# The second layer's experts: scatters inside the slots' block, and the three norms ahead of routing as one pipeline of four-tile groups

**Profile.** How to read it: one execution, slowest core, us unless ns; L and a number is a source line. 1 busy time by engine, 2 the same in 40 slices (tenths; PEclk the granted TensorE clock), 3 DMA queues, 4 the chain that set the end, 5 groups by cost and what they waited for, 6 DMA issues and landing times. The chain is left out here.

```text
span 2525.3 us, 34541 instructions
## 1 busy us (share of the span) xinstructions
PE 1939.4 (77%) x12096; PEld 1431.6 (57%) x12096; DVE 1284.4 (51%) x2448; ACT 774.5 (31%) x1844; POOL 302.1 (12%) x468
## 2 busy tenths in 40 slices
PE   5698799967999954099999995899850399994635
PEld 3476555543334444099999983788730288883512
DVE  5887222234777664022222225777738535436467
ACT  2466111112333321023323222666610033331343
POOL 0222011110111001411111104012210000000000
PEclk9799799988999976599999997999975699997766
DMA  2100100000000021667877743000000112210100
GB/s 82 63 2 2 38 0 0 0 0 5 1 0 0 1 82 53 238 256 292 312 293 305 301 188 91 12 1 2 1 1 0 55 51 84 76 43 6 35 0 34
DMA packets 48100, 189.81 MB, mean 75 GB/s; under 512 B 5747, under 2 KB 31707, under 8 KB 36844
## 3 DMA queue, kind: packets, MB, share of 16 engines
q0 software_dynamic: 14304, 131.08, 13.7%
q1 hardware_dynamic: 33684, 57.23, 6.5%
HBM read 171.72 MB, written 16.58 MB: 75 GB/s over the span
## 5 line engine op out<-in xcount | busy, mean ns | idle before, releaser
L1984 PEld LDWEIGHTS bank<-weights_b,expert_weights 128*128 128x128 f32 x2496 | 326.5, 193 | 16.0 <-issue 1.5
L1984 PE MATMUL bank<-weights_b,expert_weights 128*128 128x128 f32 x2496 | 331.3, 276 | 1.1 <-ACT weights_b L2015 1.1
L2044 DVE TENSOR_TENSOR weights_b<-weights_b,bank 128x128 f32<-128x128 f32 x312 | 89.5, 287 | 357.5 <-ACT weights_b L2026 354.5
L2026 ACT ACTIVATE weights_b<-bank 128x128 f32<-128x128 f32 x312 | 86.6, 278 | 293.8 <-PE bank L1984 290.4
L1149 PE MATMUL bank<-xn_feat,weights_b 128*128 x320 | 148.4, 607 | 4.1 <-DVEq L1283 4.1
L1994 PE MATMUL bank<-xn_feat,weights_b 128*128 128x256 f32 x416 | 126.5, 386 | 7.9 <-DVE weights_b L2044 7.6
L1173 DVE TENSOR_TENSOR hidden<-silu,bank 128x512 f32<-128x512 f32 x40 | 27.5, 687 | 157.6 <-ACT silu L1167 156.6
L1149 PEld LDWEIGHTS bank<-xn_feat,weights_b 128*128 128x128 f32 x320 | 62.2, 196 | 67.5 <-issue 65.4
L2326 ACT ACTIVATE p_l<-p_l,least_l 128x154 f32<-128x154 f32 x256 | 82.1, 409 | 56.3 <-DVE least_l L2365 56.3
L1416 PE MATMUL bank<-xn_feat,weights_a 128*128 128x512 f32 x192 | 92.5, 605 | 5.7 <-DVE slot_attn L1538 5.7
L267 PE MATMUL bank<-ident,xn_tok 128*128 128x128 f32 x128 | 22.7, 360 | 86.9 <-DVE xn_tok L244 86.9
(11 more groups left out here) (476 smaller groups left out, 4189.5 us busy)
## 6 DMA issues: line engine op xcount, KB each, us to landing
weights_b<-in_L_gates SPq DMA_DIRECT2D x8, 2048.0 KB, 8.0
sorted_x<-weights_b SPq DMA_DIRECT2D x1, 4992.0 KB, 16.2
weights_b<-sorted_x SPq DMA_DIRECT2D x39, 128.0 KB, 8.7
sorted_y<-weights_b SPq DMA_DIRECT2D x39, 128.0 KB, 8.0
weights_a<-place_rows_wide SPq DMA_DIRECT2D x8, 512.0 KB, 3.6
x_tok<-in_x SPq DMA_DIRECT2D x1, 2048.0 KB
out_x<-x_tok SPq DMA_DIRECT2D x4, 512.0 KB, 2.9
consts<-in_consts SPq DMA_DIRECT2D x1, 1344.0 KB
```

The source lines that it names most:

```text
L1984: mm = pe.matmul(c.banks[m % 4][:, j * SG:(j + 1) * SG], w[:, o:o + P], xsT[:, p, k, :], start=(k == 0), stop=(k == KD - 1), skip_group_ch ...
L2026: act.activation(sg[:, m % 4, :], c.banks[m % 4][:, 0:SG], ACT.Silu).then_inc(s["silu_done"], 1)
L2044: dve.tensor_tensor(hT[:, m % 4, :], sg[:, m % 4, :], c.banks[m % 4][:, SG:2 * SG], ALU.mult).then_inc(s["h_ready"], 1)
```

**Starting point.**

| | before |
|---|---|
| time, median of 3 runs | 2530.86 us (2530.61 to 2532.59) |
| the profiled execution's own time | 2527.06 us |
| its span in the trace | 2525.3 us, mean granted clock 0.883 |
| TensorE busy in the span | 1939.4 us (77%) |
| VectorE / ScalarE / GpSimd busy | 1284.4 / 774.5 / 302.1 us |
| router logits, 966.4 to 980.2 us | TensorE busy 13.78 of 13.8 us, granted clock 0.50 |
| `attn_w` product, 938.1 to 954.0 us | TensorE busy 15.74 of 15.9 us, granted clock 0.89 |
| slots, 1069 to 1500 us | TensorE busy 420.98 of 431 us, granted clock 0.99, DMA share 0.75, 285 GB/s |
| load of one slot's 128 KB from `sorted_x`, issue to landing | median 8.7 us |

**Computes.**

```python
x = x + jnp.tanh(g_xattn[1]) * _L1_xattn_ref(_layernorm(x, axis=-1), ctx_1024, ...)   # slots
x = x + jnp.tanh(g_ffn[1]) * _L1_ffn_ref(_layernorm(x, axis=-1), ...)

def _L1_ffn_ref(x, ln1_g, ln1_b, attn_w, ln2_g, ln2_b, gate_w, gate_proj, up_proj, down_proj):
    h = x + jnp.einsum('bsh,oh->bso', _layer_norm(x, ln1_g, ln1_b), attn_w)
    t = _layer_norm(h, ln2_g, ln2_b).reshape(-1, H)
    logits = jnp.einsum('th,eh->te', t, gate_w)                 # 2048 tokens, 8 experts
    top_vals, top_idx = jax.lax.top_k(logits, 2)
    rw = jax.nn.softmax(top_vals, axis=-1)
    ...
    for e in range(8):                                          # experts of 256 -> 1024 -> 256
        oe = (silu(t @ gate_proj[e].T) * (t @ up_proj[e].T)) @ down_proj[e].T
        out = out + comb[:, e:e + 1] * oe
    return h + out
```

**Modification.** The three calls of `norm_and_turn` become one block, `layer1_norms`, which works in four groups of four tiles. The output of the first norm is normalised again without being formed first: ScalarE applies a combined factor and shift to `x` (`shifted`), the factors are computed on GpSimd, and square roots are powers there. The router logits are computed in this block, into bank 6. The scatters move into the slots' block, where one gather stands ahead of them and five behind, and the slots' loads wait for all scatters; the loads of the next layer's weights are issued in the middle of the slots.

```diff
-    def turn_back(block, s):
-        @block.tensor
-        def _(pe):
-            for t in range(T):
...
-    norm_and_turn(c, c.x, c.xn, residual, names="y_ready", others=turn_back)
...
+def layer1_norms(c, t_tok, wa, wr, zero):
+    G, Q = T // 4, 4
+    slots, sorted_x = c.xnT, c.sorted_x
+    with ExitStack() as ctx:
+        sm = c.sb(ctx, "norm_factors", [P, 5, T])
+        rstd, square, both, shift, again = (sm[:, n, :] for n in range(5))
+        s = Sems(c, "zero_set turned_back y_free stat aggr small rstd_ready both_ready again_ready xn_done t_ready turned evac "
+                    "product added logits_done")
+        RB, TB_, PB, LB = (0, 1), (2, 3), (4, 5), 6
+        order = [(0, False)]
+        for g in range(1, G):
+            order += [(g, False), (g - 1, True)]
+        order += [(G - 1, True)]
+        def tiles(g):
+            return range(Q * g, Q * g + Q)
+        def part(banks, t):
+            return c.banks[banks[t % Q // 2]][:, t % 2 * D:(t % 2 + 1) * D]
+        with c.nc.Block() as block:
+            @block.sync
+            def _(sp):
+                sp.wait_ge(s["zero_set"], 1)
+                sp.dma_start(sorted_x.rearrange("(a p) d -> p a d", p=P),
+                             zero[:, :].unsqueeze(1).broadcast_to([P, SLOTS * SG // P, D])).then_inc(c.zero_stored, 16)
+            @block.tensor
+            def _(pe):
+                def turn_back(g):
+                    if g:
+                        pe.wait_ge(s["y_free"], Q * g)
+                    for t in tiles(g):
+                        for k in range(KD):
+                            mm = pe.transpose(part(RB, t)[:, k * P:(k + 1) * P], slots[:, k, t * P:(t + 1) * P], c.ident[:, :])
+                    mm.then_inc(s["turned_back"], 1)
+                def turn(g, again_):
+                    n = order.index((g, again_))
+                    pe.wait_ge(s["t_ready"], n + 1)
+                    if n:
+                        pe.wait_ge(s["evac"], n)
+                    for t in tiles(g):
+                        for k in range(KD):
+                            mm = pe.transpose(part(TB_, t)[:, k * P:(k + 1) * P], t_tok[:, t * D + k * P:t * D + (k + 1) * P], c.ident[:, :])
+                    mm.then_inc(s["turned"], 1)
+                def product(g):
+                    pe.wait_ge(s["evac"], order.index((g, False)) + 1)
+                    if g:
+                        pe.wait_ge(s["added"], Q * g)
+                    for t in tiles(g):
+                        for k in range(KD):
+                            mm = pe.matmul(part(PB, t), c.xnT[:, k, t * P:(t + 1) * P], wa[:, k, :], start=(k == 0 and t % 2 == 0),
+                                           stop=(k == KD - 1), skip_group_check=True)
+                    mm.then_inc(s["product"], 1)
+                def logits(g):
+                    pe.wait_ge(s["evac"], order.index((g, True)) + 1)
+                    for t in tiles(g):
+                        for k in range(KD):
+                            mm = pe.matmul(c.banks[LB][:, t * N_E:(t + 1) * N_E], c.xnT[:, k, t * P:(t + 1) * P], wr[:, k, :],
+                                           start=(k == 0), stop=(k == KD - 1), skip_group_check=True)
+                    mm.then_inc(s["logits_done"], 1)
+                pe.wait_ge(c.wb_loaded, c.wb_count)
+                for n in range(G + 2):
+                    if n < G:
+                        turn_back(n)
+                    if 1 <= n <= G:
+                        turn(n - 1, False)
+                        product(n - 1)
+                    if n >= 2:
+                        turn(n - 2, True)
+                        logits(n - 2)
+            @block.scalar
+            def _(act):
+                def shifted(g, again_):
+                    n = order.index((g, again_))
+                    act.wait_ge(s["again_ready"] if again_ else s["both_ready"], g + 1)
+                    if n:
+                        act.wait_ge(s["turned"], n)
+                    for t in tiles(g):
+                        ins = act.activation(tok(t_tok, t), tok(c.xn if again_ else c.x, t), ACT.Identity,
+                                             scale=(again if again_ else both)[:, t:t + 1], bias=shift[:, t:t + 1])
+                    ins.then_inc(s["t_ready"], 1)
+                def evacuate(g, again_):
+                    n = order.index((g, again_))
+                    act.wait_ge(s["turned"], n + 1)
+                    act.wait_ge(s["product"], g + 1) if again_ else act.wait_ge(s["turned_back"], g + 1)
+                    gain, bias = ("ln2g", "ln2b") if again_ else ("ln1g", "ln1b")
+                    for h in range(2):
+                        t = Q * g + 2 * h
+                        of = c.banks[TB_[h]][:, :].rearrange("p (t k n) -> p t k n", t=2, k=KD)
+                        to = c.xnT[:, :, t * P:(t + 2) * P].rearrange("p k (t n) -> p t k n", t=2)
+                        for k in range(KD):
+                            ins = act.activation(to[:, :, k, :], of[:, :, k, :], ACT.Identity, bias=c.const(bias)[:, k:k + 1],
+                                                 scale=c.const(gain)[:, k:k + 1])
+                    ins.then_inc(s["evac"], 1)
+                for g, again_ in order:
+                    shifted(g, again_)
+                    evacuate(g, again_)
+            @block.vector
+            def _(dve):
+                def stats(t, n):
+                    dve.bn_stats(c.stats[:, t, 0:6], tok(c.xn if n else c.x, t)).then_inc(s["stat"], 1)
+                def aggregate(g):
+                    for t in tiles(g):
+                        dve.bn_aggr(c.stats[:, t, 6:8], c.stats[:, t, 0:6]).then_inc(s["aggr"], 1)
+                def residual(g):
+                    dve.wait_ge(s["turned_back"], g + 1)
+                    for t in tiles(g):
+                        dve.scalar_tensor_tensor(out=tok(c.x, t), in0=part(RB, t), scalar=c.tg[:, 2:3], in1=tok(c.x, t),
+                                                 op0=ALU.mult, op1=ALU.add).then_inc(s["y_free"], 1)
+                    for t in tiles(g):
+                        dve.wait_ge(s["y_free"], t + 1)
+                        stats(t, 0)
+                    dve.wait_ge(s["stat"], 2 * g * Q if g else Q)
+                    aggregate(g)
+                def normalise(g):
+                    dve.wait_ge(s["rstd_ready"], g + 1)
+                    for t in tiles(g):
+                        dve.tensor_scalar(tok(c.xn, t), tok(c.x, t), c.stats[:, t, 6:7], rstd[:, t:t + 1],
+                                          ALU.subtract, ALU.mult).then_inc(s["xn_done"], 1)
+                def add(g):
+                    dve.wait_ge(s["product"], g + 1)
+                    for t in tiles(g):
+                        dve.wait_ge(s["xn_done"], t + 1)
+                        dve.tensor_tensor(tok(c.xn, t), tok(c.xn, t), part(PB, t), ALU.add).then_inc(s["added"], 1)
+                    for t in tiles(g):
+                        dve.wait_ge(s["added"], t + 1)
+                        stats(t, 1)
+                    dve.wait_ge(s["stat"], Q * (2 * g + 3) if g + 1 < G else Q * 2 * G)
+                    aggregate(g)
+                for g in range(G):
+                    residual(g)
+                    if g:
+                        add(g - 1)
+                    normalise(g)
+                add(G - 1)
+            @block.gpsimd
+            def _(pool):
+                steps = [0]
+                def step(ins):
+                    steps[0] += 1
+                    ins.then_inc(s["small"], 1)
+                    pool.wait_ge(s["small"], steps[0])
+                def power(to, of, eps):
+                    step(pool.tensor_tensor(to, of, eps.broadcast_to([P, Q]), ALU.add))
+                    return pool.tensor_tensor(to, to, c.neg_half.broadcast_to([P, Q]), ALU.pow)
+                def first(g):
+                    ts = slice(Q * g, Q * g + Q)
+                    mean, var = c.stats[:, ts, 6], c.stats[:, ts, 7]
+                    pool.wait_ge(s["aggr"], Q * (2 * g) if g else Q)
+                    step(power(rstd[:, ts], var, c.eps))
+                    pool.sem_inc(s["rstd_ready"], 1)
+                    step(pool.tensor_tensor(square[:, ts], rstd[:, ts], rstd[:, ts], ALU.mult))
+                    step(pool.tensor_tensor(square[:, ts], square[:, ts], var, ALU.mult))
+                    step(power(square[:, ts], square[:, ts], c.eps))
+                    step(pool.tensor_tensor(both[:, ts], square[:, ts], rstd[:, ts], ALU.mult))
+                    negated(shift[:, ts], mean, both[:, ts]).then_inc(s["both_ready"], 1)
+                def negated(to, mean, factor):
+                    step(pool.tensor_tensor(to, mean, factor, ALU.mult))
+                    return pool.tensor_scalar(to, to, -1.0, None, ALU.mult)
+                def second(g):
+                    ts = slice(Q * g, Q * g + Q)
+                    mean, var = c.stats[:, ts, 6], c.stats[:, ts, 7]
```

(89 more changed lines are left out.)

**Outcome.** The edit saved 0.69% of the run time.

The changed kernel takes 2513.89 us (median of 4 runs, 2512.95 to 2514.31) against 2530.74 us for the kernel before beside it (4 runs, 2527.84 to 2532.59): a ratio of 0.9931, with a 95% interval of 0.9916 to 0.9946, or 17 us less. The forecast was 2508, with a range of 2498 to 2519.

The account below looks back on a forecast made before the run. Two chains of serial hand-overs, norms and scatters, were taken to bound the kernel where the change acts, not one engine's work. Savings of 9 + 13.7 = about 23 us, none hidden, gave 2508 us, between 2498 and 2519.

Parts of the forecast that it names:

- Norms and scatters are two chains of hand-overs in series, and no part of the gain is hidden: Norms and scatters: serial hand-overs bound them, not one engine's work; about 23 us saved, none hidden, as routing, scatters, slots follow.
- Norms: 9 us saved: First turn-back to routing's first copy: the four-group pipeline takes about 73 us in place of 81.6.
- The stretch from the norms to the first gather: Routing, between the norms and the first gather: the prediction gave it no term of its own.
- Five gathers off the front of the queue: 6.2 us: Ahead of the first scatter: five of six gathers leave the queue's front, 1.25 us each, 6.2 us saved.
- The tail from the last scatter to the first slot: 7.5 us saved: Last scatter's issue to first slot's transpose: 20.5 us becomes 13, about 3 for the last scatter and 9 for the load.
- The next layer's loads leave the head of the slots' block: Ahead of the slots' loads: the tail loses these loads, counted within its fall from 20.5 to 13 us.
- The strongest way to a slower time: Norms and first slots: steady steps of 22 us, not 15, first load and slots 15 late; about 2537 us; slower 0.04.

**Why the prediction came within its range, and which steps of it missed.**

The forecast was a gain of about 23 us to 2508; the kernel took 2513.89 us, 17 us less than before. The main cause of what was measured is two shortened serial stretches, the norms ahead of routing and the way from the first gather of expert weights to the first slot, less one new stall. The first slot of the experts starts 23.5 us earlier, and a single stall in the middle of the slots, with the lower clock behind it, costs 9.6 us, so that the last slot starts 16.4 us earlier. With only that stall taken away, by issuing the next layer's 4 MB of weights at the head of the slots' block, the kernel took 2505.83 us.

- *Norms and scatters are two chains of hand-overs in series, and no part of the gain is hidden.* The chains held. With the norms undone alone the kernel took 2520.61 us, 6.7 above the changed one, with the scatters undone alone 2524.01 (2517.23 to 2526.08), 10.1 above it. That the two add up to the whole 17 us is closer than the spread of the second allows one to claim; by the ratios they are 6.8 and 8.4 us. What didn't hold is that the gain goes through the slots undiminished.
- *Norms: 9 us saved.* Measured 7.3 us (81.6 to 74.3). The forecast's own terms (13 for filling the pipeline, 9 for the second product's step, two steady steps of 15, 17 for draining, 3 for hand-overs and 3 for the barrier ahead of routing) make 75 us and not the 73 that it gave, so by its terms 6.6 us were to be saved. That sum came close to the measured 74.3 by luck, since its terms missed both ways. Filling took 15.8 us against 13: GpSimd's chain ahead of the first shift took 4.2 us (forecast 3.4), ScalarE's shift 2.1 (1.7), the first turn 2.0 at a granted clock of 0.50 (1.4). Draining took 20.8 against 17: its product took 5.9 us and not 3.9, and shift and turn were again 2.1 and 2.0. The steady steps took 14.1 and 13.5 us against 15, and the hand-over to routing 0.8 us where the barrier was put at 3. Inside the steps the sizes are wrong too. The product of four tiles was put at 3.9 us from a stretch that ran at a granted clock of 0.89; in the pipeline the products were granted 0.63 to 0.69 and took 5.4 to 5.9 us. The logits were put at 3.4 us from a stretch at 0.50; three of the four groups took 1.95 us at 1.00.
- *The stretch from the norms to the first gather* was put at no change. From the routing's last step to the first gather pass 4.0 us and not 1.9. With only the norms undone it is 1.9 us, with only the scatters undone 4.1, so it belongs to the new norms. What it is the trace doesn't show: GpSimd's idle time ahead of the gather has no releaser.
- *Five gathers off the front of the queue: 6.2 us.* First gather to first scatter fell from 7.7 to 1.5 us, exactly that. With only this order undone the kernel took 2519.11 us, 5.2 more. But the start of the slots moved by 3.2 us only: gathers behind the scatters go with a slower load of the first slot (5.1 us from issue to use, against 2.1 with nothing behind the scatters). The other 2.6 us in that trace are slots that ran longer at a granted clock of 0.50 (the first took 11.0 us against 9.4), which the forecast had not counted.
- *The tail from the last scatter to the first slot: 7.5 us saved.* Measured 13.0 us (20.5 to 7.5), the term most under-sized. The load is issued 2.4 us after the last scatter's issue, not 9.1, since no block ends and no other load stands between; and it is used 5.1 us after its issue, not 11.4 (forecast 9). The 11.4 us before go with the 4 MB ahead of it on the queue: with the old scatters and these 4 MB back the first load took 11.1 us again.
- *The next layer's loads leave the head of the slots' block.* This is the step that failed most clearly. The prediction counted what they cost at the head and not what they would cost where they went. There they put 4 MB ahead of one slot's 128 KB on SyncE's queue, beside gathers that already kept the DMA engines 0.75 to 0.8 busy. That load was used 31.6 us after its issue, TensorE had 24.3 us of work in hand, and waited for 7.3 us; another 2.1 us went in the slot behind it, at a granted clock of 0.50. With the same four loads spread over four rounds, 1 MB each, the kernel took 2506.93 us and no slot waited, though the DMA engines were full for 12 us at a time (391 GB/s); so neither their bytes nor the middle of the loop cost the time, only all four in a row ahead of one small load. The Trainium skill's page "DMA: Bandwidth & Descriptors", section "Queues, rings and completion order", says that each DMA engine takes the descriptors of one ring in order, and alternates between rings at packet boundaries. By that rule a small load waits for all that its own queue had before it, while the gathers on GpSimd's queue go on taking their turns; this case's trace agrees: in the same stretch a gather of 2 MB on GpSimd's queue landed after 11.7 us (median 8.5), the 128 KB on SyncE's after 31.5 (median 8.5).
- *The strongest way to a slower time: GpSimd's and ScalarE's fixed order, and late gathers that starve the first slots.* That was to make steady steps of 22 us and hold up the first load and slots by 15 us. It didn't come: the steady steps took 14 us, no slot waited for expert weights, and the first load was slower by 3 us with the late gathers than without them. The idea that a late DMA holds up the slots was right, but it was the other moved DMA, in the middle.

That the total fell so near the forecast is in part luck, as the errors cancelled: 5.5 us more than forecast from the tail, against 7.0 lost in the slots (9.6 by the stall, less 2.6 by shorter other slots), 2.1 ahead of the first gather and 1.7 less from the norms, 5.3 us net (forecast 22.7, measured 17.4).

**What to carry to other kernels.**

When a bulk load leaves the critical path, price it where it lands: count the bytes that then stand ahead of the next small load on the same queue, divide by the rate that is left beside the other traffic, and compare with the work in hand. As an estimate for this case: between the 304 GB/s of these slots in the kernel before and the 420 that the engines reached lie 116 GB/s, so 4.2 MB take 36 us (the load came after 31.6, with 24.3 us of work in hand), and 1 MB takes 9 us (it landed after 10.9). Two places cost nothing: a stretch in which the issuing engine waits anyway and nothing small is due (here the 40 us of scatters, 8.1 us less than the changed kernel) and the same place in pieces (7.0 us less); the ranges of the two touch. Add to a stall what the clock takes behind it, here 2.1 us on 7.3. And the granted clock of short matmuls between idle gaps differs from group to group (products at 0.63 to 0.69, most logits at 1.00, after the same 2.0 us of idle time), so price such a term at both levels and carry the two as its bounds.

**What the runs showed of the hardware that was not expected.**

- An issue on SyncE's queue can itself take long: with 4 MB ahead of it a 128 KB load held the queue for 15.59 us (17.31 with the norms undone alone, 17.43 with the gathers ahead alone, both with the same 4 MB ahead), against a median of 0.38 us. What stands behind it in SyncE's program is late too: the next store was issued at 1271.13, 7.7 us after its data was ready.
- The DMA engines carried 404 to 420 GB/s at a DMA share of 1.0 while gathers and 4 MB of plain loads overlapped, against 276 to 315 GB/s in stretches of the slots of the kernel before.
- GpSimd's powers cost 1.04 us for 128x4 elements, four to five times its other operations of that size (0.20 to 0.27 us), and in the new pipeline they are 12.5 us of its busy time.
- After the stall of 7.3 us the granted clock was 0.50 for about the next 4 us of TensorE's work, and after one of 7.4 us in the kernel with the gathers ahead of the scatters for about 6 us; the slot behind took 2.1 and 2.9 us more than its like.
- The first gather came 2.1 us later whenever the new norms ran ahead of the routing (4.0 to 4.3 us in five kernels, 1.9 in the two with the old norms); the cause stays open.
